# A list of expert blocks made in two parts: 96 full blocks after 52 tiles, the rest and the pads during the expert stage

## The chip, the cores and the metric

The kernel runs on one core of a Trainium2 chip. The metric is the device time of one execution in microseconds; the time of a kernel is the median of its runs.

## The reference, cut to what matters

128 sequences of 64 tokens with 128 features go through a gated cross-attention and then through a mixture of 8 experts, of which each token uses its best two.

```python
x = x + tanh(g_xattn[0]) * cross_attention(layernorm(x), ctx)     # 16 heads of 8, rotary, softmax
xt = layernorm(x).reshape(-1, 128)                                # 8192 tokens
logits = xt @ gate_w.T + gate_b
top_v, top_i = top_k(logits, 2)
h0 = einsum('td,ehd->eth', xt, w0) + b0[:, None, :]               # 8 experts, hidden 256
h1 = einsum('td,ehd->eth', xt, w1) + b1[:, None, :]
out_all = einsum('eth,edh->etd', h0 * silu(h1), w2) + b2[:, None, :]
w = softmax(top_v)
x = x + tanh(g_ffn[0]) * sum(w * out_all[the two chosen experts])
```

With the inputs of the reference the 16384 pairs of token and expert fall on the experts as 1401, 1266, 4381, 1471, 3562, 2468, 1370 and 465; after the first 52 tiles of 128 tokens they stand at 1158, 1012, 3521, 1145, 2983, 1999, 1155 and 339.

## The kernel before, in words

**Attention and routing (steps).** A tile is 128 tokens; there are 64. All engines run one software pipeline: in step s each works on tile s minus a lag that the constants at the top give (SCORE 6, GATE 12, SCATTER 18 and so on). Tiles are ranked in groups of four (ROUTE, PLACE 17): VectorE (DVE) reads the running fill of each expert's region (`base`), makes the row numbers `place_i`, and moves `base` on. GpSimd (POOL) then writes two rows a token, each with its weight and its home slot, into the DRAM tensor `rows_by_expert` with two indirect DMAs a tile (L812), 128 in all. POOL also does a part of the rotary product (`q_part`, L851) and the norm factors, in one program order. ScalarE (ACT) writes `routed` (L729) once the scatter of the tile eight back has landed.

**The block list.** When the last group is ranked DVE turns `base` into a list of 136 blocks of 128 rows in one word each (L1077 to L1117): the row to start at, the expert, and a bit that says whether the ring slot needs another expert's weights. The list is by expert, 11, 10, 35, 12, 28, 20, 11 and 4 blocks, 131 in all, then 5 empty ones. It is computed on all partitions alike, 136 words wide, with intermediate tiles of 128 x 1088.

**The expert stage (laps).** A lap is 8 blocks, one for each slot of a ring; there are 17. SyncE (SP) reads a lap's 8 words into registers (`listed`, L364) and issues for each block a load of its rows (`rows`, L457, 65 KB) and, if the bit is set, of the expert's weights (`wall`, L460, 450 KB). From the second lap on a `rows` load waits until DVE has copied the weights column of the block eight back (`weight_done`), and a `wall` load until the result of the block eight back has its bias (`yb_done`). TensorE (PE) turns the rows (L644) and multiplies (L667, L653), ACT applies silu, DVE multiplies (L1137) and adds the bias (L1146), POOL scatters the result (L885). For block j DVE first copies `home_i` (L1127), and waits before it until the result scatter of block j-8 has landed (`y_out`). In DVE's program order `home_i` of block j comes ahead of L1137 of block j-1 and L1146 of block j-2. PE may run two blocks ahead of DVE.

**What stands between the two.** SP waits for `pad_ready` (the last ranking), writes 8 pads of zero rows behind the experts' rows (L442), and then waits for the list, the experts' weights, every row scatter and the pads before the first load (L445 to L449). POOL's result scatters stand behind all its row scatters. After block 135 a last stage reads the results back (L476) and adds them to `x`.

Of the kernel before, what the change touches and what calls it, by code (L numbers as in the profile page):

```python
# [18 lines left out]
I32 = mybir.dt.int32  # L19
U32 = mybir.dt.uint32  # L20
ALU = mybir.AluOpType
# [3 lines left out]
P = 128  # L25
# [13 lines left out]
NOWHERE = 2 * TOKENS  # L39

# [64 lines left out]
def flamingo_block(nc, a, out):  # L105
    with ExitStack() as ctx:
        def sb(name, shape, dt=F32):
            return ctx.enter_context(nc.sbuf_tensor(name, shape, dt))
# [5 lines left out]
        rows_dram = nc.dram_tensor("rows_by_expert", [E * REGION + P, ROW], F32, kind="Internal").ap()  # L114
        wall_dram = nc.dram_tensor("weights_by_expert", [E * P, WALL], F32, kind="Internal").ap()
# [90 lines left out]
        blk_iota = sb("blk_iota", [P, BLOCKS])  # L206
        passed = sb("passed", [P, BLOCKS, E])
        passed_n = sb("passed_n", [P, BLOCKS, E])
        blk_e = sb("blk_e", [P, BLOCKS])
        blk_first = sb("blk_first", [P, BLOCKS])  # L210
        blk_live = sb("blk_live", [P, BLOCKS])
        blk_rel = sb("blk_rel", [P, BLOCKS])
        blk_row = sb("blk_row", [P, BLOCKS])
        blk_em = sb("blk_em", [P, BLOCKS])
        blk_row_i = sb("blk_row_i", [P, BLOCKS], I32)
        blk_new = sb("blk_new", [P, BLOCKS])
        blk_code = sb("blk_code", [P, BLOCKS])
# [98 lines left out]
        pad_ready = sem("pad_ready")  # L316
        r_in = [sem(f"rows_in{i}") for i in range(8)]
# [51 lines left out]
        def _(sp):  # L369
# [81 lines left out]
            def load_blocks(lap, again):  # L451
                code = listed(mybir.EngineType.SP, blk_row_i, 8 * lap, 8, 16 * E * REGION + 15,
# [324 lines left out]
        def _(pool):  # L777
# [22 lines left out]
            nc.gpsimd.iota(blk_iota[:], [[1, BLOCKS]], base=0, channel_multiplier=0,  # L800
# [410 lines left out]
```

## Time and profile before

| | us |
|---|---|
| median of 3 runs (lowest, highest) | 669.35 (668.56, 670.05) |
| the profiled execution | 670.23 |
| its span | 668.4 |
| DVE finishes the list | 399.5 |
| last row scatter issued by POOL | 408.7 |
| first load of the expert stage issued | 411.9 |
| last `home_i` (block 135) | 620.8 |

Times inside a profile are from the span's start. The profile is of one execution, which took 0.88 us more than the median.

### The profile page before, as it was taken

The page shows a single profiled execution, that of the slowest core. Times are in us where ns is not written, and L with a number is a line of the kernel's source. Part 1 is how long each engine was busy: PE and PEld are TensorE (multiplying, and loading weights), DVE is VectorE, ACT ScalarE, POOL GpSimd, SP SyncE. Part 2 cuts the span into 40 slices and gives each one's busy share as a digit, 9 for nine tenths or more (in the row PEclk, how much of TensorE's full clock was granted, in tenths as well). Part 3 has the DMA queues.
Part 4 walks back from the last instruction along what each step waited for, and adds up shares of the span by engine and source line. Part 5 has one row for each costly group of instructions (what it writes and reads, how often), then busy time and mean ns, then how long its engine had stood idle before and what let it go on. Part 6 is the DMA issues. An engine that isn't in the chain of part 4 may idle for free.

```text
span 668.4 us, 23340 instructions
## 1 busy us (share of the span) xinstructions
PE 546.5 (82%) x6379; PEld 448.3 (67%) x6379; DVE 492.6 (74%) x1863; ACT 441.7 (66%) x1215; POOL 449.9 (67%) x643
## 2 busy tenths in 40 slices
PE   1789999999999999999999301999999999999300
PEld 0456777677677777777766201988999999999300
DVE  6478999999999999999998360555666566656332
ACT  1477888888888888888888200666777677776200
POOL 5542457887888888788887764456666666657465
PEclk9899999999999999999999555899999999999755
DMA  3221212323213232121111023897348837589399
GB/s 100 66 66 51 70 51 64 90 64 84 71 61 86 64 86 66 57 75 55 47 41 41 32 64 99 273 318 255 91 116 292 292 93 223 175 289 306 134 326 316
DMA packets 81050, 86.11 MB, mean 129 GB/s; under 512 B 15932, under 2 KB 65503, under 8 KB 81008
## 3 DMA queue, kind: packets, MB, share of 16 engines
q1 hardware_dynamic: 72304, 68.59, 33.9%
q0 software_dynamic: 8448, 16.93, 7.2%
q8 instruction: 21, 0.34, 0.2%
q14 instruction: 21, 0.17, 0.1%
q10 hardware_dynamic: 256, 0.07, 0.1%
HBM read 92.80 MB, written 25.91 MB: 178 GB/s over the span
## 4 chain that ended last, share of the span: by engine, by line
PE 47%; issue 11%; POOL 10%; DMA 10%; DVE 10%; SPq 7%; ACT 3%; ACTq 1%; DVEq 1%; POOLq 0%
PE ps L667 14%; PE ps L653 7%; PE ps L535 5%; PE ps L595 5%; POOL rows_by_expert L812 4%; PE ps L521 4%; DMA k_bd<-results_by_slot 3%; PE ps L579 3%; DMA rows<-rows_by_expert 3%; DMA rows_by_expert<-routed,place_i 2%; SPq L406 2%; DVE peak L982 2%; PE ps L644 2%; PE ps L568 2%; POOL rstd L832 1%
## 5 line engine op out<-in xcount | busy, mean ns | idle before, releaser
L885 POOL DMA_INDIRECT results_by_slot<-yw,home_i x136 | 133.7, 983 | 84.2 <-DVE home_i L1127 66.9
L812 POOL DMA_INDIRECT rows_by_expert<-routed,place_i x128 | 126.9, 992 | 36.9 <-issue 33.2
L667 PE MATMUL ps<-rows_t,wall 128*128 128x128 f32 x1088 | 145.5, 277 | 0.0
L667 PEld LDWEIGHTS ps<-rows_t,wall 128*128 128x128 f32 x1088 | 134.3, 194 | 0.0
L1137 DVE SCALAR_TENSOR_TENSOR act_t<-ps,wall,silu 128x128 f32<-128x128 f32 x272 | 82.9, 346 | 69.6 <-ACT silu L760 65.2
L760 ACT ACTIVATE silu<-ps,wall 128x128 f32<-128x128 f32 x272 | 85.2, 364 | 55.0 <-PE ps L667 54.9
L535 PEld LDWEIGHTS ps<-ident,probs 128*128 128x128 f32 x512 | 54.6, 141 | 56.3 <-issue 37.5
L698 ACT COPY probs_t<-ps 128x512 f32<-128x512 f32 x128 | 68.9, 589 | 30.6 <-PE ps L535 30.5
L653 PE MATMUL ps<-wall,act_t 128*128 128x128 f32 x544 | 84.1, 277 | 1.4 <-DVE act_t L1137 1.4
L982 DVE TENSOR_REDUCE peak<-ps 128x16 f32<-128x1024 f32 x64 | 77.6, 1213 | 5.4 <-PE ps L521 5.2
L989 DVE TENSOR_TENSOR probs<-ps,peak 128x1024 f32<-128x1024 f32 x64 | 78.4, 1224 | 0.2
L521 PE MATMUL ps<-k_bd,q_rot 64*64 64x512 f32 x512 | 70.6, 621 | 9.2 <-DMA k_bd<-k_rot 4.5
L595 PE MATMUL ps<-turned,kq_by_dim 128*128 128x256 f32 x256 | 73.1, 409 | 2.1 <-ACT turned L702 1.4
L736 ACT ACTIVATE probs<-probs 128x512 f32<-128x512 f32 x128 | 72.9, 617 | 0.7 <-DVE probs L989 0.4
L653 PEld LDWEIGHTS ps<-wall,act_t 128*128 128x128 f32 x544 | 71.9, 192 | 2.1 <-DVE act_t L1137 1.8
L535 PE MATMUL ps<-ident,probs 128*128 128x128 f32 x512 | 70.3, 280 | 3.6 <-ACT probs L736 3.4
L644 PE MATMUL ps<-ident,rows 128*128 128x128 f32 x136 | 38.6, 284 | 30.5 <-DMA rows<-rows_by_expert 30.3
L752 ACT COPY rows_t<-ps 128x128 f32<-128x128 f32 x136 | 35.8, 263 | 31.9 <-PE ps L644 31.8
L766 ACT ACTIVATE yw<-y_sb,weight 128x128 f32<-128x128 f32 x136 | 54.3, 399 | 2.0 <-DVE y_sb L1146 2.0
L702 ACT COPY turned<-ps 128x512 f32<-128x512 f32 x75 | 45.1, 601 | 13.4 <-PE ps L549 9.7
L595 PEld LDWEIGHTS ps<-turned,kq_by_dim 128*128 128x128 f32 x256 | 44.0, 191 | 12.2 <-issue 1.4
L961 DVE TENSOR_TENSOR rope_mul<-ps,by_dim 128x512 f32<-128x512 f32 x64 | 44.1, 689 | 10.4 <-PE ps L595 8.3
(135 smaller groups left out, 1056.9 us busy)
## 6 DMA issues: line engine op xcount, KB each, us to landing
wall<-weights_by_expert SPq DMA_DIRECT2D x136, 450.0 KB
rows<-rows_by_expert SPq DMA_DIRECT2D x136, 65.0 KB
k_bd<-results_by_slot SPq DMA_DIRECT2D x16, 512.0 KB, 5.0
x_sb<-in_x SPq DMA_DIRECT2D x64, 64.0 KB, 2.3
ctx_in<-in_ctx SPq DMA_DIRECT2D x64, 64.0 KB
k_bd<-k_rot SPq DMA_DIRECT2D x256, 16.0 KB
out<-x_sb SPq DMA_DIRECT2D x16, 256.0 KB, 4.4
results_by_slot<-yw,home_i POOLq DMA_INDIRECT x136
```

The costliest lines, as they stand in the source:

```text
L521: last = nc.tensor.matmul(score_ps[64 * b:64 * b + 64, u, :], q_rot[rows_u, n, 2 * h + b, :], k_bd[rows_u, n, :, P * h + 64 * b:P * h + 64 ...
L535: last = nc.tensor.transpose(pt_ps[:, u, j * P:(j + 1) * P], probs[:, r, u, 2 * j:2 * j + 2, :].rearrange("p h k -> p (h k)"), ident[:])
L595: last = nc.tensor.matmul(proj_ps[:, 256 * turn:256 * turn + 256], w[:, turn, :], turned[:, r:r + 2, src, :], start=True, stop=True)
L653: last = nc.tensor.matmul(ps[:, 6 + r, 0:D], act_t[:, r, c, :], wall[:, q, 2 * H + c * D:2 * H + (c + 1) * D], start=(c == 0), stop=(c == 1))
L667: last = nc.tensor.matmul(ps[:, 2 * r + w, c * P:(c + 1) * P], wall[:, q, w * H + c * P:w * H + (c + 1) * P], rows_t[:, r, :], start=True, ...
L736: nc.scalar.activation(v, v, ACT.Exp, scale=SCALE).then_inc(exp_done, 1)
L760: nc.scalar.activation(silu[:, r, c, :], ps[:, 2 * r + 1, c * P:(c + 1) * P], ACT.Silu, bias=wall[:, (k - HIDDEN) % 8, WALL - 2 + c:WALL - ...
L812: nc.gpsimd.indirect_dma_start(out=rows_dram, out_offset=bass.IndirectOffsetOnAxis(ap=place_i[:, r, slot:slot + 1], axis=0), in_=routed[:, ...
L885: nc.gpsimd.indirect_dma_start(out=result_dram, out_offset=bass.IndirectOffsetOnAxis(ap=home_i[:, r, :], axis=0), in_=yw[:, r, :], in_offs ...
L982: nc.vector.tensor_reduce(peak[:, r], v, AX.X, ALU.max).then_inc(peak_done, 1)
L989: nc.vector.tensor_tensor(probs[:, r], v, peak[:, r].unsqueeze(3).to_broadcast([P, 2, 8, S]), ALU.subtract).then_inc(shifted, 1)
L1137: last = nc.vector.scalar_tensor_tensor(act_t[:, r, c, :], ps[:, 2 * r, c * P:(c + 1) * P], wall[:, (k - GLU) % 8, WALL - 4 + c:WALL - 3 + c],
```

## The change

The block list is made in two parts. After `place_i` of tiles 48 to 51 DVE counts the full blocks of each expert and lists the first 96 of them. SP reads that list, waits for the scatters of tiles 0 to 51 alone, and loads the first lap; then it writes the pads and goes on to lap 11. When all tiles are ranked DVE lists the other 40 blocks: of each expert what the first part did not take. SP fetches that list after lap 11.

With the counts above the full blocks after 52 tiles are 9, 7, 27, 8, 23, 15, 9 and 2, so part one takes 9, 7, 27, 8, 23, 15, 7 and 0, and part two has 2, 3, 8, 4, 5, 5, 4 and 4 (35 blocks) and 5 empty ones. The weights are loaded when a slot's expert changes, and in both parts' first lap. Loads of `wall` by lap:

| | laps 0 to 11 | laps 12 to 16 | sum |
|---|---|---|---|
| before | 8 5 6 5 0 0 0 8 4 4 0 0 | 8 0 4 5 7 | 64 |
| changed | 8 7 8 0 0 5 8 3 0 6 2 7 | 8 8 8 8 7 | 93 |

The list now stands one block to a partition (a column of 96 or 40 words). `fetch_words` writes the column to DRAM and reads it back as one row, and SP waits for both.

```diff
+EARLY_TILES = 52
+EARLY = 96
...
+        words_dram = nc.dram_tensor("block_words", [BLOCKS, 1], I32, kind="Internal").ap()
...
-            sp.wait_ge(pad_ready, 1)
-            for quad in (0, 4):
-                for at in listed(mybir.EngineType.SP, pad_i, quad, 4, (E - 1) * REGION + TOKENS):
-                    sp.dma_start(rows_dram[bass.ds(at, P), :], pad_rows[:]).then_inc(pads, 16)
-
-
-            sp.wait_ge(list_ready, 1)
-            sp.wait_ge(w_in2, 48 * E + 16)
-            for q in scat:
-                sp.wait_ge(q, 32 * T // 8)
-            sp.wait_ge(pads, 16 * (E + 1))
+            def fetch_words(part, first, count):
+
+                sp.wait_ge(list_ready, part + 1)
+                sp.dma_start(words_dram[first:first + count, :], blk_word[0:count, part:part + 1]).then_inc(words_in, 16)
+                sp.wait_ge(words_in, 32 * part + 16)
+                sp.dma_start(blk_words[:, first:first + count],
+                             words_dram[first:first + count, :].rearrange("b a -> a b")).then_inc(words_in, 16)
+                sp.wait_ge(words_in, 32 * part + 32)
...
+            fetch_words(0, 0, EARLY)
+            sp.wait_ge(w_in2, 48 * E + 16)
+            for q in range(8):
+                sp.wait_ge(scat[q], 32 * ((EARLY_TILES - 1 - q) // 8 + 1))
             load_blocks(0, False)
-            with sp.Fori(1, BLOCKS // 8) as lap:
+
+            sp.wait_ge(pad_ready, 1)
+            for quad in (0, 4):
+                for at in listed(mybir.EngineType.SP, pad_i, quad, 4, (E - 1) * REGION + TOKENS):
+                    sp.dma_start(rows_dram[bass.ds(at, P), :], pad_rows[:]).then_inc(pads, 16)
+
+            with sp.Fori(1, EARLY // 8) as lap:
+                load_blocks(lap, True)
+            fetch_words(1, EARLY, BLOCKS - EARLY)
+            for q in scat:
+                sp.wait_ge(q, 32 * T // 8)
+            sp.wait_ge(pads, 16 * (E + 1))
+            with sp.Fori(EARLY // 8, BLOCKS // 8) as lap:
                 load_blocks(lap, True)
...
+            def count_blocks(n, edges, counts):
+
+                nc.vector.tensor_tensor(fill[:], base[:], bases[:], ALU.subtract).then_inc(lst, 1)
+                dve.wait_ge(lst, n + 1)
+                nc.vector.tensor_tensor(over[:], fill[:].unsqueeze(2).to_broadcast([P, E, T]),
+                                        edges[:].unsqueeze(1).to_broadcast([P, E, T]), ALU.is_gt).then_inc(lst, 1)
+                dve.wait_ge(lst, n + 2)
+                nc.vector.tensor_reduce(counts[:], over[:], AX.X, ALU.add).then_inc(lst, 1)
+                dve.wait_ge(lst, n + 3)
+                return n + 3
+
+            def list_words(n, counts, weights, first, part):
+
+                src, dst = counts, ends
+                for hop in (1, 2, 4):
...
+                    nc.vector.tensor_tensor(dst[:, hop:E], src[:, hop:E], src[:, 0:E - hop], ALU.add).then_inc(lst, 1)
...
+                for back in range(2):
+                    nc.vector.tensor_scalar(passed[:, back, :], src[:], blk_at[:, back:back + 1], None,
+                                            ALU.is_le).then_inc(lst, 1)
...
+                nc.vector.scalar_tensor_tensor(blk_word[:, part:part + 1], blk_row[:], 16.0, blk_code[:],
+                                               ALU.mult, ALU.add).then_inc(list_ready, 1)
+                return n + 11
...
+                    if isinstance(ii, int) and 4 * g + 4 == EARLY_TILES:
+                        dve.wait_ge(base_s, g + 1)
+                        list_words(count_blocks(0, marks_full, full), full, full, None, 0)
...
+            n = count_blocks(lst_early, marks, blocks_of)
+            nc.vector.tensor_scalar(taken[:], start_e[:], -1.0, float(EARLY), ALU.mult, ALU.add).then_inc(lst, 1)
             dve.wait_ge(lst, n + 1)
...
+            nc.vector.scalar_tensor_tensor(taken[:], taken[:], 0.0, full[:], ALU.max, ALU.min).then_inc(lst, 1)
+            dve.wait_ge(lst, n + 2)
+            nc.vector.tensor_tensor(left[:], blocks_of[:], taken[:], ALU.subtract).then_inc(lst, 1)
...
+            list_words(n + 6, left, weight_e, taken[:, 0:1], 1)
```

What stands in the program's order, first on DVE in step 65, behind the row numbers of tiles 48 to 51. Before, the rotary product of the next step (`rope_mul`) follows at once:

```order
L1068 TENSOR_REDUCE place_f<-place 128x8
L1070 CAST place_i<-place_f 128x8
L961 TENSOR_TENSOR rope_mul<-ps,by_dim 128x512
L982 TENSOR_REDUCE peak<-ps 128x16
L986 MAX top<-logits 128x8
```

Now the first part of the list stands between; the "..." stand for more instructions on one to sixteen elements a partition:

```order
L1158 CAST place_i<-place_f 128x8
L984 TENSOR_TENSOR fill<-base,bases 128x8
L986 TENSOR_TENSOR over<-fill,marks_full 128x512
L989 TENSOR_REDUCE full_blocks<-over 128x8
L997 COPY ends<-full_blocks 128x1
...
L1003 TENSOR_SCALAR passed<-ends,blk_at 128x8 x2
L1006 TENSOR_TENSOR start_e<-ends,full_blocks 128x8
...
L1032 SCALAR_TENSOR_TENSOR blk_word<-blk_row,blk_code 128x1
L1049 TENSOR_TENSOR rope_mul<-ps,by_dim 128x512
```

24 instructions have moved in ahead of `rope_mul`. On SP, between the last weights DMA of the setup and the second lap, it was the pads and then the first loads:

```order
L437 DMA weights_by_expert<-b_cols 128x8x4
L364 TENSOR_LOAD pad_i
L364 ISA x8
L442 ISA
L442 DMA rows_by_expert<-pad_rows 128x130
...
L364 TENSOR_LOAD blk_row_i
L457 ISA
L457 DMA rows<-rows_by_expert 128x130
```

Now two small DMAs and the whole first lap stand ahead of the pads:

```order
L453 DMA weights_by_expert<-b_cols 128x8x4
L458 DMA block_words<-blk_word 96x1
L460 DMA blk_words<-block_words 1x96
L380 TENSOR_LOAD blk_words
L470 ISA
L470 DMA rows<-rows_by_expert 128x130
...
L473 DMA wall<-weights_by_expert 128x900
L380 TENSOR_LOAD pad_i
```

Later on SP, where one loop over laps 1 to 16 ran through, there are now two loops, with the second fetch of words between them:

```order
L487 COMPARE_AND_BRANCH
L458 DMA block_words<-blk_word 40x1
L460 DMA blk_words<-block_words 1x40
L493 UNCONDITIONAL_BRANCH
L493 ISA
L380 TENSOR_LOAD blk_words
```

The loads of lap 12 have moved behind these two DMAs and the waits on them.

## Rows read from the trace of the kernel before

**Rows 1.** The page: span, and the granted clock in 40 slices.
```profile
span 668.4 us, 23340 instructions
...
PEclk9899999999999999999999555899999999999755
```

**Rows 2.** Waits of SP's queue over the span (total, times, longest).
```profile
SPq L364 <- DVE pad_i L1076: 38.2, 1, 38.2
```

**Rows 3.** Timeline of step 65 on DVE and POOL (start, duration).
```profile
347.77 0.69 DVE L961 TENSOR_TENSOR rope_mul<-ps,by_dim 128x512 f32<-128x512 f32 x1
...
349.31 0.73 POOL L851 TENSOR_TENSOR q_part<-rope_mul,qb_tab 128x256 f32<-128x256 f32 x1
```

**Rows 4.** Timeline: DVE makes the list.
```profile
389.63 0.15 DVE L1077 TENSOR_TENSOR fill<-base,bases 128x8 f32<-128x8 f32 x1
...
390.55 0.69 DVE L1083 TENSOR_REDUCE blocks_of<-over 128x8 f32<-128x512 f32 x1
...
391.48 0.15 DVE L1091 COPY ends_b<-ends 128x1 f32<-128x1 f32 x1
...
391.74 0.17 DVE L1091 COPY ends<-ends_b 128x2 f32<-128x2 f32 x1
...
399.21 0.30 DVE L1117 SCALAR_TENSOR_TENSOR blk_row_i<-blk_row,blk_code 128x136 int32<-128x136 f32 x1
```

**Rows 5.** Chain of work: a row scatter, the last one's landing, a late rows load.
```profile
364.51 0.96 POOL rows_by_expert L812
...
408.72 2.29 DMA rows_by_expert<-routed,place_i
...
526.11 5.14 DMA rows<-rows_by_expert
```

**Rows 6.** Timeline of SP: pads, then the first load of some laps.
```profile
391.52 5.44 SPq L442 DMA_DIRECT2D rows_by_expert<-pad_rows  x8
...
462.34 0.34 SPq L457 DMA_DIRECT2D rows<-rows_by_expert  x1
...
473.43 0.34 SPq L457 DMA_DIRECT2D rows<-rows_by_expert  x1
...
496.63 0.34 SPq L457 DMA_DIRECT2D rows<-rows_by_expert  x1
...
509.60 0.34 SPq L457 DMA_DIRECT2D rows<-rows_by_expert  x1
...
556.15 0.34 SPq L457 DMA_DIRECT2D rows<-rows_by_expert  x1
```

**Rows 7.** Timeline of DVE: home_i of blocks 8, 32, 40, 96 and 135.
```profile
429.96 0.14 DVE L1127 CAST home_i<-rows 128x1 int32<-128x1 f32 x1
...
468.72 0.15 DVE L1127 CAST home_i<-rows 128x1 int32<-128x1 f32 x1
...
480.31 0.14 DVE L1127 CAST home_i<-rows 128x1 int32<-128x1 f32 x1
...
563.03 0.14 DVE L1127 CAST home_i<-rows 128x1 int32<-128x1 f32 x1
...
620.84 0.14 DVE L1127 CAST home_i<-rows 128x1 int32<-128x1 f32 x1
```

**Rows 8.** Busy time by stretch: PE, PEld, DVE, ACT, POOL, granted clock, DMA share, GB/s.
```profile
521.55:533.51 11.96, 11.04 (x98) 10.66 (x97) 7.06 (x37) 8.13 (x31) 7.66 (x8) 1.00 0.91 303
...
565.00:569.00 4.00, 4.00 (x37) 3.96 (x37) 2.81 (x14) 2.79 (x12) 2.79 (x3) 1.00 1.02 392
610.00:618.00 8.00, 8.00 (x74) 8.00 (x73) 5.48 (x30) 5.73 (x23) 5.49 (x6) 1.00 1.03 366
```

**Rows 9.** The page: DMA issues, KB each, median us to landing.
```profile
rows_by_expert<-pad_rows SPq DMA_DIRECT2D x9, 65.0 KB, 2.5
```

**Rows 10.** Timeline of PE: the eight hidden products of a block, at both clocks.
```profile
416.49 1.91 PE L667 MATMUL ps<-rows_t,wall 128*128 128x128 f32 x8
...
423.49 1.06 PE L667 MATMUL ps<-rows_t,wall 128*128 128x128 f32 x8
```

More of the change, by code:

```diff
@@ L39 @@
 NOWHERE = 2 * TOKENS
+EARLY_TILES = 52
+EARLY = 96
+assert EARLY_TILES % 4 == 0 and EARLY % 8 == 0
+assert EARLY * P + E * (P - 1) < 2 * EARLY_TILES * P + P
 NORM1, XN, TURN, VALUE, SCORE, PROB, BACK, WO, XN2, GATE, TOP, SCATTER = -3, 0, 1, 3, 6, 7, 8, 9, 11, 12, 13, 18
@@ L205, in flamingo_block @@
         ends_b = sb("ends_b", [P, E])
[L206 to L217, printed above, removed]
+        marks_full = sb("marks_full", [P, T])
+        start_e = sb("start_e", [P, E])
+        full = sb("full_blocks", [P, E])
+        taken = sb("taken", [P, E])
+        left = sb("left", [P, E])
+        weight_e = sb("weight_e", [P, E])
+        blk_at = sb("blk_at", [P, 2])
+        lap_first = sb("lap_first", [P, 1])
+        passed = sb("passed", [P, 2, E])
+        passed_n = sb("passed_n", [P, E])
+        blk_e = sb("blk_e", [P, 2])
+        blk_em = sb("blk_em", [P, 2])
+        blk_before = sb("blk_before", [P, 1])
+        blk_live = sb("blk_live", [P, 1])
+        blk_rel = sb("blk_rel", [P, 1])
+        blk_row = sb("blk_row", [P, 1])
+        blk_new = sb("blk_new", [P, 1])
+        blk_code = sb("blk_code", [P, 1])
+        blk_word = sb("blk_word", [P, 2], I32)
+        blk_words = sb("blk_words", [1, BLOCKS], I32)
         rows = sb("rows", [P, 8, ROW])
@@ L1084, in _ @@
-            dve.wait_ge(lst, 3)
-            nc.vector.tensor_copy(ends[:], blocks_of[:]).then_inc(lst, 1)
-            dve.wait_ge(lst, 4)
-            n = 4
-            src, dst = ends, ends_b
-            for hop in (1, 2, 4):
-                nc.vector.tensor_copy(dst[:, 0:hop], src[:, 0:hop]).then_inc(lst, 1)
-                nc.vector.tensor_tensor(dst[:, hop:E], src[:, hop:E], src[:, 0:E - hop], ALU.add).then_inc(lst, 1)
-                n += 2
-                dve.wait_ge(lst, n)
-                src, dst = dst, src
@@ L1112, in _ @@
-            nc.vector.tensor_tensor(blk_row[:], blk_rel[:], blk_live[:], ALU.mult).then_inc(lst, 1)
-            nc.vector.scalar_tensor_tensor(blk_code[:], blk_em[:], 2.0, blk_new[:], ALU.mult, ALU.add).then_inc(lst, 1)
-            dve.wait_ge(lst, n + 10)
-            nc.vector.scalar_tensor_tensor(blk_row[:], blk_e[:], float(REGION), blk_row[:], ALU.mult, ALU.add).then_inc(lst, 1)
-            dve.wait_ge(lst, n + 11)
-            nc.vector.scalar_tensor_tensor(blk_row_i[:], blk_row[:], 16.0, blk_code[:], ALU.mult, ALU.add).then_inc(list_ready, 1)
+            nc.vector.tensor_tensor(weight_e[:, 0:E - 1], left[:, 0:E - 1], taken[:, 1:E], ALU.subtract).then_inc(lst, 1)
@@ L1120, in block_step @@
+            nc.vector.tensor_copy(weight_e[:, E - 1:E], left[:, E - 1:E]).then_inc(lst, 1)
+            dve.wait_ge(lst, n + 5)
+            nc.vector.tensor_tensor(weight_e[:], weight_e[:], taken[:], ALU.add).then_inc(lst, 1)
+            list_words(n + 6, left, weight_e, taken[:, 0:1], 1)
             def block_step(ii, k):
```

66 lines of the change are left out of this document (42 added, 24 removed).

## The prediction

> **What bounds the kernel now.** I read the page first: in its slices 22 to 24 (368 to 418 us) the granted clock is 0.5, that is 1.2 GHz, and 1.0 (2.4 GHz) on both sides [rows 1]. It is the seam between attention and expert stage. The waits of SP's queue say what SP does there: it waits 38.2 us for `pad_ready`, from about 351 to 389.6 [rows 2], and again until the last row scatter has landed, 2.29 us after the start of its issue at 408.72, so at 411.0 [rows 5]. The chain of work runs through POOL's scatters from 389.5 to there and through nothing else. So POOL bounds the seam, and the list (399.5, [rows 4]) is hidden behind it.
>
> The expert stage is read from `home_i`, once a block. Undisturbed, PE sets the pace: blocks 32 to 40 take 11.59 us (468.72 to 480.31, [rows 7]), 1.45 a block. From block 8 (429.96) to 96 (563.03) 11 laps take 133.1, 5.5 over 11 x 11.6; the excess stands in the laps behind bursts of `wall` loads. From 96 to 135 (620.84) it is 57.8 [rows 7]. SP is close behind: a lap without `wall` loads took it 462.34 to 473.43, 11.09 us, one with eight 496.63 to 509.60, 12.97 [rows 6]. So a `wall` load costs SP 0.235 us, and a lap with more than two is slower on SP than PE's 11.6. What saves it is the lead: the loads of lap 12 begin at 556.15, 6.9 us ahead of `home_i` of block 96 [rows 6, 7].
>
> **The seam after the change.**
> 1. *The first list on DVE.* The trace has its form in the late list: from the start of `fill` to `ends_b` 1.85 us (389.63 to 391.48, [rows 4]), of which one step of 0.21 is gone, 1.64; each hop of two small operations 0.26 (391.48 to 391.74); a dependent small one 0.2, with 0.07 for each that goes along. Three hops 0.8, then six steps of two or three and a last one, 1.95: 4.4 us in all. It stands ahead of `rope_mul` (347.77), and POOL's `q_part` reads that and follows it at 349.31, on the chain [rows 3]. `rope_mul` moves to 352.2 and its result to 352.9, so POOL is 3.6 us late, and with it all its scatters. POOL has nothing to catch up with: what it waits for behind this comes over ACT, PE and DVE from its own work. If POOL had slack the cost would be 0; if none, 4.4. I take 3.6.
> 2. *The first lap.* SP is free at 351 and the list is there at 352.2. Fetch, then the scatters of tile 51, the last of which POOL issues at 364.51 [rows 5], with 3.6 and 2.3 at 370.4. Eight blocks are loaded by 384, while SP only waited before. Their 4.2 MB run beside the row scatters' landings; I take nothing for it, up to 2 us if ACT's wait on them lengthens.
> 3. *The late list.* It loses its wide operations: count 1.64, `taken` to `weight_e` five steps, 1.1, the list part 2.7: 5.4 us instead of 9.9 (389.63 to 399.5, [rows 4]). DVE is then free at 389.63 + 3.6 + 5.4 = 398.6. PE has turned and multiplied the first two blocks by then.
> 4. *The pads.* 5.44 us of issue [rows 6], from about 394 to 399, then lap 1, seven `wall` loads. Block 8's rows are needed no earlier than 416 (step 5), so the pads cost nothing. Without that cover they would cost 5.4.
> 5. *Where the stall goes.* POOL's result scatters still stand behind all row scatters. `home_i` of block 8 waits for the scatter of block 0, which POOL issues one scatter (1.27) after its last row scatter: 408.72 + 3.6 + 1.27 = 413.6, landed 2.3 later, 415.9. Until then DVE can end L1137 of block 6 only. From 398.6 that is seven blocks, 10 us at the fast pace, 20 at the slow one (eight products took 1.91 us at 1.2 GHz and 1.06 at 2.4, [rows 10]; a block then takes up to 2.9). Before, the clock came up between 416.5 and 423.5 [rows 10], within 12 us of the first load, and in the slice from 417.8 it is 0.8 on the mean [rows 1]; so I take some 14 us for the seven blocks, less than the 17 there are, and POOL as the bound. `home_i` of block 8 moves from 429.96 to 415.9: **-14.1**.
>
> **Laps 1 to 11.** PE's pace gives 127.6 us. The `wall` loads come in three bursts (15, 16 and 15 loads, in laps 1 to 2, 5 to 7 and 9 to 11) instead of two (16 in laps 1 to 3, behind lap 0's eight, and 16 in laps 7 to 9). The first burst of before cost 4.0, with no lead at its start (429.96 to 468.72 is 38.8 for three laps of 11.6, [rows 7]), the second the other 1.5. After the change each finds a lead: 3 x 1.4, 4 us. Block 96 would be due at 415.9 + 127.6 + 4 = 547.5, **-15.5** against 563.03.
>
> **The second fetch.** SP has spent 3 x 11.09 + 15 x 0.235 = 36.8 us on laps 9 to 11 where PE needs 34.8, so its lead is 6.9 - 2.0 = 4.9. Then come two DMAs, each waited for. The nearest row for a small one is the pad's, 2.5 us to landing [rows 9]; behind `wall` loads a 65 KB load took 5.14 [rows 5]. I take 4 for the first, 2.5 for the second and 1 for issue and the waits: 7.5. Bounds: 5 (both on an idle queue) and 10 (both like the 5.14). The Trainium skill, DMA: Bandwidth & Descriptors, "Anatomy of one DMA", puts a fixed part of about 2 us on each DMA, mostly the receipt of the write, worst to HBM; by it alone the fetch would be 4 us and the gain 3.5 us larger. The row of 2.5 agrees with it for an idle queue. The first load of lap 12 is issued at 547.5 - 4.9 + 7.5 = 550.1, against 556.15 before: **-6.1** is left, and no lead.
>
> **Laps 12 to 16.** Now 39 `wall` loads instead of 24, so SP's pace counts: 4 x 12.97 = 51.9, lap 16 at 602.0. In it seven loads of 1.5 us, then the rows of block 135 with up to 5.1 to landing: 15.6 to its `home_i`, 617.6 against 620.84. **-3.2.** What follows (47.6 us) is unchanged.
>
> Does DMA carry it? A full lap moves 8 x (460.8 + 66.6 + 65.5) KB = 4.74 MB, five laps without the one load 23.3 MB: 358 GB/s at SP's pace. Behind bursts of `wall` loads it moved 392 GB/s in 565 to 569 and 366 in 610 to 618, both at a DMA share above 1.0, but 303 at 0.91 in 521.55 to 533.51, which makes 333 at full share [rows 8]. The last is nearest in mixture, the others in load; I take 360, no extra cost. At 333 the five laps take 69.9 us instead of 64.9. The same page, "Where 436 GB/s comes from", sets about 358 GB/s for one core on HBM; the rows of 392 and 366 go past it, and by it the laps would take 65 us, as here.
>
> **Sum.** In the profiled execution: 668.4 - 3.2 = 665.2 of span, 670.23 - 3.2 = 667.0 of time. That execution is 0.88 above the median, so against the median: 669.35 - 3.2 = **666.1 us**. A difference of less than 0.2% (1.3 us) is about what this measurement can't tell from none.
>
> **Rivals.**
> - *DMA bound in the last laps.* 39 loads in a row build a queue, each rows load lands 5 us late or more, and the pace is that of 333 GB/s: +5.0, result 671.1, 1.8 slower than before. For it: a rows load took 5.14 us in the middle of a burst of eight, and PE lost 0.9 us in that stretch [rows 5, 8]. Against it: 392 and 366. It turns the sign where DMA gives less than 23.3 MB in 68.1 us, 342 GB/s. This is the rival on the other side. 24%.
> - *The gain at the seam stays.* The fetch takes 5 us, the bursts cost 1, the last rows land in 3.5: -2.5, -3 and -1.6, result 659.0. For it: SP's pace was never slowed by DMA in lap 7. Against it: SP can't do a full lap in less than 12.97, so more than 10 us is out. 16%.
> - *The seam gives less.* The clock stays at 1.2 GHz while PE waits for DVE and then for POOL, so block 8 is reached at about 419 instead of 415.9, or the stall behind it brings the low clock back for a few us: +3, result 669. For it: in the seam before PE's gaps went with 0.5 [rows 1]. Against it: before, the clock came up within the first blocks of the same work. 14%.
> - *The change does nothing at the seam*, because SP comes to the first fetch late: the row of 38.2 us speaks against it; 1%.
> - My forecast, with its own range of 662 to 668: 45%.
>
> **How the numbers follow.** The DMA rival is slower in most of its width (the sign turns at 342 GB/s, and it holds 333 and less): 19 slower, 5 same. The third is 9 same, 5 slower. Faster: 45 + 16 = 61; same 5 + 9 = 14; slower 25 with the last. The range reaches from the second rival's 659 to the first's 671.1 with a fetch of 9 us, 672.6; about 2 in 10 lie outside.
>
> **What would show it.** `home_i` of block 8 near 416 with DVE waiting for a result scatter; POOL's last row scatter near 412; DVE's late list over near 399; the first load of lap 12 near 550; five laps of SP 13 us apart; `home_i` of block 135 near 618. I am wrong if POOL isn't late after step 65, if the fetch is hidden, or if the last laps are more than 13.3 apart.

## The result and the profile after

The changed kernel takes 674.55 us (median of 4 runs, 673.26 to 675.04) against 669.64 for the kernel before on the same chip: a ratio of 1.0073, 95% interval 1.0053 to 1.0092. It is 4.9 us slower. The forecast was 666.1 with a range up to 672.5, so both the sign and the range missed. The profiled execution took 673.26 with a span of 671.5. Against the profiled execution of before (670.23, span 668.4) that is 3.0 us, less than the medians differ, since it is the fastest of its four.

Times of single events come from one profiled execution of each kernel, and these are shifted against one another before the change has any part in it: the `q_part` ahead of the list stands at 338.42 in the kernel before, at 337.40 in the changed one and at 336.18 in the kernel of experiment 2, which is the kernel before up to its list. Where a shift of one or two microseconds matters, stretches inside one execution are compared.

The page first: the low clock of the seam is less deep and over sooner (0.8, 0.6, 0.6 in the slices from 353 to 403 us, where 0.5, 0.5, 0.5, 0.8 stood from 368 to 434, [rows 1]), and a new dip has appeared, 0.8 in the slice from 554. The expert stage now has a stall inside it.

```profile
span 671.5 us, 23383 instructions
...
PEclk9899999999999999999998669999999998999755
```

Step 65 on DVE (start, duration), the counterpart of [rows 3]: the list runs from 346.31 to `blk_word`, and `rope_mul` starts at 350.98.

```profile
346.31 0.16 DVE L984 TENSOR_TENSOR fill<-base,bases 128x8 f32<-128x8 f32 x1
...
350.90 0.16 DVE L1032 SCALAR_TENSOR_TENSOR blk_word<-blk_row,blk_code 128x1 int32<-128x1 f32 x1
350.98 0.69 DVE L1049 TENSOR_TENSOR rope_mul<-ps,by_dim 128x512 f32<-128x512 f32 x1
```

The list costs 4.67 us (350.98 - 346.31), forecast 4.4. On POOL the `q_part` before it starts at 337.40, the next one waits 3.31 us, a norm factor then waits 2.94 us for `mv`, DVE's norm statistics, and at the end stands the last row scatter (L843), with the first result scatter (L916) behind it:

```profile
337.40 0.73 POOL L882 TENSOR_TENSOR q_part<-rope_mul,qb_tab 128x256 f32<-128x256 f32 x1
...
351.75 0.72 POOL L882 TENSOR_TENSOR q_part<-rope_mul,qb_tab 128x256 f32<-128x256 f32 x1 [3.31 <-DVE rope_mul L1049]
...
365.69 0.19 POOL L859 TENSOR_TENSOR neg_mean<-mv,minus_one 128x4 f32<-128x4 f32 x1 [2.94 <-DVE mv L1147]
...
413.36 0.95 POOL L843 DMA_INDIRECT rows_by_expert<-routed,place_i  x1 [0.30 <-issue]
414.62 1.00 POOL L916 DMA_INDIRECT results_by_slot<-yw,home_i  x1 [0.30 <-issue]
```

The kernel before has:

```profile
338.42 0.74 POOL L851 TENSOR_TENSOR q_part<-rope_mul,qb_tab 128x256 f32<-128x256 f32 x1
...
360.72 0.20 POOL L828 TENSOR_TENSOR neg_mean<-mv,minus_one 128x4 f32<-128x4 f32 x1 [0.92 <-DVE mv L1059]
```

From one `q_part` to the next it takes 10.89 us (338.42 to 349.31, [rows 3]), now 14.35. From there to the last row scatter it takes 59.41 (to 408.72, [rows 5]), now 61.61. So POOL loses 3.46 us at step 65 and another 2.2 behind it, 5.7 together. Behind step 65 it waits 0.56 and 2.94 us for `mv`, where the kernel before waits 0.92 once. The last row scatter is only 4.6 us later in the two executions because this one was 1.0 ahead at the start.

The chain of work (start, duration) shows the landing of the result scatter, and later the second fetch:

```profile
414.62 3.81 DMA results_by_slot<-yw,home_i
...
542.88 7.95 DMA block_words<-blk_word
550.85 1.36 DMA blk_words<-block_words
```

The result scatter lands at 418.43 and releases `home_i` of block 8. The second fetch holds SP from 542.88 to the first load of lap 12 at 553.41, 10.5 us, of which writing 40 words of 4 bytes is 7.95.

SP's timeline from step 65 on, to be set beside [rows 6]: first fetch, first lap, pads, lap 1, and then the first loads of laps 12 to 14.

```profile
351.08 0.34 SPq L458 DMA_DIRECT2D block_words<-blk_word  x1
358.26 0.27 SPq L460 DMA_DIRECT2D blk_words<-block_words  x1
373.12 0.38 SPq L470 DMA_DIRECT2D rows<-rows_by_expert  x1
...
397.30 5.76 SPq L485 DMA_DIRECT2D rows_by_expert<-pad_rows  x8
404.17 0.36 SPq L470 DMA_DIRECT2D rows<-rows_by_expert  x1
...
553.41 0.37 SPq L470 DMA_DIRECT2D rows<-rows_by_expert  x1
...
566.92 0.34 SPq L470 DMA_DIRECT2D rows<-rows_by_expert  x1
...
580.23 0.34 SPq L470 DMA_DIRECT2D rows<-rows_by_expert  x1
```

Even the first write of words, with one pad (349.12) and a small DMA of weights (349.75) just ahead of it on SP's queue, took 7.2 us (351.08 to 358.26). That one is hidden, since the first lap waits for scatters until 373.

`home_i` (now L1188) of blocks 8, 95, 96 and 135, beside [rows 7]:

```profile
418.45 0.15 DVE L1188 CAST home_i<-rows 128x1 int32<-128x1 f32 x1 [6.44 <-DMA results_by_slot<-yw,home_i]
...
548.21 0.15 DVE L1188 CAST home_i<-rows 128x1 int32<-128x1 f32 x1 [0.50 <-DMA results_by_slot<-yw,home_i]
...
557.18 0.15 DVE L1188 CAST home_i<-rows 128x1 int32<-128x1 f32 x1
...
622.83 0.15 DVE L1188 CAST home_i<-rows 128x1 int32<-128x1 f32 x1
```

Block 8 is 11.5 us earlier than before (429.96). Block 96 is 8.97 behind block 95, where 1.45 is the pace, and only 5.9 earlier than before (563.03). Block 135 is 2.0 later than before (620.84). The waits between 540 and 625 (total, times, longest) hold one long one of PE, and the windows (PE, PEld, DVE, ACT, POOL, granted clock, DMA share, GB/s) show the hole and a stretch of the last laps:

```profile
PE ps L673 <- DMA rows<-rows_by_expert: 10.1, 8, 7.3
```

```profile
541.00:557.00 16.00, 8.62 (x68) 8.20 (x67) 5.41 (x28) 5.69 (x22) 6.64 (x7) 0.84 0.52 189
...
571.00:585.00 14.00, 13.39 (x113) 12.68 (x114) 8.43 (x42) 9.39 (x35) 7.88 (x9) 1.00 1.02 355
```

PE works 8.6 of the 16 us up to 557.

### The profile page after: what moved, and what is told of

The parts are those of the page before. It is cut to its first block and busy times, and to the rows that moved or that the text cites. A ratio compares the mean times of both kernels' runs of the same rounds, so it can differ in the third digit from the quotient of the medians.

```text
span 671.5 us, 23383 instructions
## 1 busy us (share of the span) xinstructions
PE 556.7 (83%) x6379; PEld 454.6 (68%) x6379; DVE 493.4 (73%) x1895; ACT 442.7 (66%) x1215; POOL 448.8 (67%) x644
## 5 line engine op out<-in xcount | busy, mean ns | idle before, releaser
L916 POOL DMA_INDIRECT results_by_slot<-yw,home_i x136 | 133.6, 982 | 81.8 <-DVE home_i L1188 50.5
L843 POOL DMA_INDIRECT rows_by_expert<-routed,place_i x128 | 126.3, 987 | 37.2 <-issue 33.2
L696 PE MATMUL ps<-rows_t,wall 128*128 128x128 f32 x1088 | 147.9, 280 | 0.1
L696 PEld LDWEIGHTS ps<-rows_t,wall 128*128 128x128 f32 x1088 | 136.4, 197 | 0.5 <-ACT rows_t L781 0.5
L682 PE MATMUL ps<-wall,act_t 128*128 128x128 f32 x544 | 86.1, 282 | 8.8 <-DVE act_t L1198 8.8
L731 ACT COPY turned<-ps 128x512 f32<-128x512 f32 x75 | 45.0, 600 | 13.5 <-PE ps L578 9.6
L673 PE MATMUL ps<-ident,rows 128*128 128x128 f32 x136 | 40.0, 295 | 10.7 <-DMA rows<-rows_by_expert 10.1
L737 ACT COPY v_bd<-ps 64x128 f32<-64x128 f32 x128 | 34.5, 269 | 20.9 <-PE ps L608 18.5
```

The source lines that it names most:

```text
L682: last = nc.tensor.matmul(ps[:, 6 + r, 0:D], act_t[:, r, c, :], wall[:, q, 2 * H + c * D:2 * H + (c + 1) * D], start=(c == 0), stop=(c == 1))
L696: last = nc.tensor.matmul(ps[:, 2 * r + w, c * P:(c + 1) * P], wall[:, q, w * H + c * P:w * H + (c + 1) * P], rows_t[:, r, :], start=True, ...
L843: nc.gpsimd.indirect_dma_start(out=rows_dram, out_offset=bass.IndirectOffsetOnAxis(ap=place_i[:, r, slot:slot + 1], axis=0), in_=routed[:, ...
L916: nc.gpsimd.indirect_dma_start(out=result_dram, out_offset=bass.IndirectOffsetOnAxis(ap=home_i[:, r, :], axis=0), in_=yw[:, r, :], in_offs ...
```

## The experiments

Each ratio is against the kernel before on the same chip, with its 95% interval. `home_i` names the last block's where no block is given. The expert stage ends with it, and some 48 us follow in every kernel.

**1. The second fetch taken off the path.** The 40 words are written before lap 1 and read back behind it, so nothing stands between laps 11 and 12.

```
-with sp.Fori(1, EARLY // 8) as lap:
-    load_blocks(lap, True)
-fetch_words(1, EARLY, BLOCKS - EARLY)
+sp.wait_ge(list_ready, 2)
+sp.dma_start(words_dram[EARLY:BLOCKS, :], blk_word[0:BLOCKS - EARLY, 1:2]).then_inc(words_in, 16)
+load_blocks(1, True)
+sp.wait_ge(words_in, 48)
+sp.dma_start(blk_words[:, EARLY:BLOCKS], words_dram[EARLY:BLOCKS, :]...).then_inc(words_in, 16)
+with sp.Fori(2, EARLY // 8) as lap:
+    load_blocks(lap, True)
+sp.wait_ge(words_in, 64)
```

> The changed kernel, but part two's words are sent to DRAM before lap 1 and read back after it, so nothing is waited for ahead of lap 12. Theory A (the loss stands in the second fetch: 10.5 us from its issue to the first load of lap 12, 7.5 of them uncovered on PE): block 96 near 549.7 instead of 557.2, the last laps at the same 13.3 us, so the whole ends 8 to 10 us earlier, at 665 to 667 by the median. Rival B (DMA is the bound of laps 12 to 16 and would take back an earlier start): home_i of block 135 stays within 2 us of 622.8 and the time at 672 to 675. Rival C (the fetch done earlier only moves its cost to the seam): block 8 later than 421.

Measured 666.61 us, ratio 0.9953 (0.9937 to 0.9969). Against the changed kernel's 674.55 that is 7.9 us. SP's timeline has the first load of lap 12 at 549.62, 3.8 earlier than the changed kernel. DVE's timeline has blocks 8, 96 and 135 at:

```profile
420.40 0.15 DVE L1194 CAST home_i<-rows 128x1 int32<-128x1 f32 x1 [7.22 <-DMA results_by_slot<-yw,home_i]
...
554.86 0.15 DVE L1194 CAST home_i<-rows 128x1 int32<-128x1 f32 x1
...
619.02 0.14 DVE L1194 CAST home_i<-rows 128x1 int32<-128x1 f32 x1
```

The time is where it was expected, block 96 is not: it was expected near 549.7. This profiled execution took 669.03 us, the slowest of its seven and 2.4 above their median, so its rows stand late. Block 8 came 1.95 us later than in the changed kernel, 1.25 of it behind the `q_part` ahead of the list (338.10 here, 337.40 there), with the first result scatter landing after 4.98 us instead of 3.81. So a part of the fetch's cost did move to the seam, as rival C had it. Block 96 is still 2.3 earlier. The fetch between laps 11 and 12 turned a gain into a loss: without it there the change is 2.7 us faster than before.

**2. The `wall` loads of the last laps, in the kernel before.**

```
+nc.vector.memset(blk_new[:, 96:BLOCKS], 1.0).then_inc(lst, 1)
```

> The kernel before with the weight bit set for all of blocks 96 to 135: 40 loads in laps 12 to 16 instead of 24, nothing else changed. It prices the extra loads alone, with SP's lead of 6.9 us at lap 12. Theory A (laps at 13.3 us once the lead is used): lap 16 begins at 609 instead of 604.5 and the kernel is 4 to 5 us slower. Rival (PE's pace hides them because of the lead): within 1 us of before. Rival (DMA bound, as at 333 GB/s): 8 us or more slower.

Measured 672.35 us, ratio 1.0048 (1.0031 to 1.0066), 3.0 us slower than the kernel before, where 4 to 5 were expected. On SP's timeline the first load of lap 12 is issued at 552.95. The laps are 12.96, 13.11, 12.95 and 13.22 apart. `home_i` of block 96 is at 559.82 and that of block 135 at 622.26, 62.4 us apart where the kernel before took 57.8. So five full laps cost 4.6 us in this stretch and 3.0 by the medians; the difference stays open. Both rivals, within 1 us and 8 us or more, are out. The changed kernel's laps are 13.2 to 13.5 apart, a little slower still.

**3. The early list alone, in the kernel before.** The same 24 operations on DVE at the same place; their result is used by nothing.

```
                     nc.vector.tensor_copy(place_i[:, tiles, :], place_f[:]).then_inc(place_i_s, 1)
+                    if isinstance(ii, int) and 4 * g + 4 == 52:
+                        dve.wait_ge(base_s, g + 1)
+                        early_list()
```

> The kernel before with the 24 DVE instructions of the first list in step 65, their result unused. It prices the list alone. Theory A (POOL is the bound of the seam and has no slack against DVE in step 65): q_part waits 3.3 us, every later row scatter and the end are 3 to 4 us later. Rival (the delay is absorbed by waits behind it): under 1.3 us.

Measured 675.25 us, ratio 1.0076 (1.0049 to 1.0102): 5.9 us for an insertion of 4.5 (346.05 to 350.54 on DVE's timeline), where 3 to 4 were expected. POOL's timeline:

```profile
351.31 0.72 POOL L858 TENSOR_TENSOR q_part<-rope_mul,qb_tab 128x256 f32<-128x256 f32 x1 [3.63 <-DVE rope_mul L1002]
...
413.41 0.96 POOL L819 DMA_INDIRECT rows_by_expert<-routed,place_i  x1 [0.30 <-issue]
```

And `home_i` of block 8 on DVE's, 429.96 before [rows 7]:

```profile
437.08 0.15 DVE L1171 CAST home_i<-rows 128x1 int32<-128x1 f32 x1
```

From the `q_part` ahead of the list (336.69 here) to the last row scatter it takes 76.7 us, where the kernel before takes 70.3 (338.42 to 408.72) and the kernel of experiment 2 takes 70.1 (336.18 to 406.29). So the list costs POOL 6.4 us, not 3.6, and alone as much as the whole change does. In this kernel's chain block 8 waits for its rows load, issued at 429.21 behind eight `wall` loads and 5.88 us long.

**4. What the write of words costs by itself.** Behind the last store of the changed kernel SP issues eight small DMAs, each waited for, in two rounds. One execution of this kernel was taken.

```
+for again in range(2):
+    for dst, src in (
+            (words_probe[0:96, 0:1], blk_word[0:96, 0:1]),
+            (words_probe[0:40, 0:1], blk_word[0:40, 0:1]),
+            (words_probe[0:8, 0:1], blk_word[0:8, 0:1]),
+            (words_apart[0:96, 0:1], blk_word[0:96, 0:1]),
+            (words_apart[0:96, 0:128], probe_rows[0:96, :]),
+            (words_probe[0:96, 0:1].rearrange("b a -> a b"), blk_words[:, 0:96]),
+            (probe_col[0:96, 0:1], blk_word[0:96, 0:1]),
+            (probe_row[:, 0:96], words_probe[0:96, 0:1].rearrange("b a -> a b"))):
+        probe(n, dst, src)
+        n += 1
```

> The changed kernel with 16 small DMAs behind its last store, each waited for, in two rounds of eight: 96, 40 and 8 words of 4 bytes, one from each partition, to one DRAM row; 96 such words to DRAM places 512 bytes apart; 96 rows of 512 bytes; 96 words from one partition to DRAM; 96 words of 4 bytes from SBUF to SBUF; 96 words read back from DRAM. Theory A (many 4-byte writes into the same few DRAM lines wait for each other): the first two 7 to 8 us, 8 words less, 512 bytes apart and whole rows near 2 to 3 us. Rival B (any 4-byte write to DRAM is slow, wherever it goes): apart also 7 us, rows of 512 bytes 2 to 3. Rival C (the column of 96 partitions is slow to read): SBUF to SBUF also near 7.

The timeline of SP in the first round. From one start to the next is the time of issue, transfer, receipt and wait. The next two starts are 690.99 and 692.14, which opens the second round.

```profile
672.19 0.35 SPq L531 DMA_DIRECT2D probe_words<-blk_word  x1
...
678.77 0.34 SPq L531 DMA_DIRECT2D probe_words<-blk_word  x1
...
684.10 0.27 SPq L531 DMA_DIRECT2D probe_words<-blk_word  x1
...
685.24 0.31 SPq L531 DMA_DIRECT2D probe_apart<-blk_word  x1
...
686.61 0.31 SPq L531 DMA_DIRECT2D probe_apart<-probe_rows  x1
...
688.11 0.23 SPq L531 DMA_DIRECT2D probe_words<-blk_words  x1
...
689.17 0.64 SPq L531 DMA_DIRECT2D probe_col<-blk_word  x1
```

| what | round 1, us | round 2, us |
|---|---|---|
| 96 words from 96 partitions, side by side in DRAM | 6.58 | 6.14 |
| 40 words, the same way | 5.33 | 5.26 |
| 8 words, the same way | 1.14 | 1.15 |
| 96 words from 96 partitions, 512 B apart in DRAM | 1.37 | 1.37 |
| 96 rows of 512 B | 1.50 | 1.48 |
| 96 words out of one partition, side by side | 1.06 | 1.07 |
| 96 words from 96 partitions to another SBUF column | 1.82 | 1.74 |
| 96 words read back into one partition | 1.15 | - |

The time does not come from the number of words (96 of them take 1.37 us when apart) or from their bytes (512 B each take 1.50). Nor is it the column of 96 partitions that is slow to read: to another SBUF column it takes 1.82. What is slow is many partitions writing 4 bytes each beside one another in DRAM, as theory A had it. That these writes wait for one another there is the likely reason, but no run looks inside a write. The Trainium skill, DMA: Bandwidth & Descriptors, "Specifications", says that transfers under 512 B are done as read-modify-write. Both spacings of the 96 words fall under it, so by that rule alone they would cost the same. The trace has 6.58 against 1.37 us, so beside the size it is decisive where the words lie.

**5. The words 512 B apart, in the changed kernel.**

```
-words_dram = nc.dram_tensor("block_words", [BLOCKS, 1], I32, kind="Internal").ap()
+words_dram = nc.dram_tensor("block_words", [BLOCKS, P], I32, kind="Internal").ap()
...
-sp.dma_start(words_dram[first:first + count, :], blk_word[0:count, part:part + 1]).then_inc(words_in, 16)
+sp.dma_start(words_dram[first:first + count, 0:1], blk_word[0:count, part:part + 1], ...).then_inc(words_in, 16)
```

> The changed kernel with one thing altered: the words are written to DRAM places 512 bytes apart and read back from there, both fetches where they were. The probe had such a write at 1.4 us where the dense one took 6.1 to 6.6. Theory A (the dense write is what the second fetch costs): from its issue to the first load of lap 12 about 4 us instead of 10.5, and the time 5 to 7 us under the changed kernel's 674.6, at 668 to 670. Rival (any wait at that place costs the same because the lead is lost to the drain of earlier loads): 673 or more.

Measured 671.83 us, ratio 1.0035 (1.0021 to 1.0049), 2.7 less than the changed kernel. The direction is as expected, the size about half. The chain says why:

```profile
544.39 4.98 DMA block_words<-blk_word
549.39 2.23 DMA blk_words<-block_words
...
552.83 1.92 DMA rows<-rows_by_expert
```

On an idle queue 96 such words take 1.37 us; here 40 take 4.98. What differs is what was issued ahead: SP's last DMA before the fetch is a 450 KB `wall` load. That this is the cause is argued, since no run has the fetch at this place without these loads. So of the 10.5 us of the second fetch 2.1 go away when the words lie apart, and 8.4 stay (544.39 to 552.83), most of them in the two DMAs, 4.98 and 2.23. The slow write and the wait behind the loads overlap: 5.3 adjacent on an idle queue, 5.0 apart behind the loads, 7.95 adjacent behind the loads.

**6. Fewer blocks listed early, more tiles ranked first.** Three kernels with the hoist of experiment 1, only two laps in part one (16 blocks), and the list made after 52, 56 or 60 tiles. The later it is made, the fewer of POOL's scatters stand behind it.

```
-EARLY_TILES = 52
-EARLY = 96
+EARLY_TILES = 56
+EARLY = 16
```

> The hoisted variant with 16 blocks in part one instead of 96, still listed after 52 tiles. Wall loads by lap: 8 7 8 5 0 0 0 8 4 4 0 0 8 0 4 5 7, 68 in all, like before but for the first laps. Theory A (what is left of the loss in the hoisted variant is the 25 extra loads in laps 12 to 16 and the bursts): seam as in the hoisted variant, block 8 near 420, then the 191 us of before to block 135, and a time of 659 to 661. Rival (the seam's gain is lost in laps 2 and 3, where 20 loads stand in a row): 664 or more.

> As the 16-block variant after 52 tiles, but listed after 56, in step 69, where DVE has less to do. Theory A (the list delays the seam by what DVE has to do behind it): the delay of 5.5 us of the row scatters falls to 1 to 4 and the time to 656 to 659. Rival (the list costs the same 5 us at any step until the scatters end): as after 52 tiles.

> The same listed after 60 tiles, in step 73, where DVE waits for PE 2.7 us and POOL runs ahead. Theory A: no delay of the row scatters at all; the loads of lap 0 begin near 399 when tile 59 has landed, PE has 14 us for seven blocks before block 8 is let go near 414, and the time is 653 to 656. Rival (seven blocks at the low clock do not fit into that time): block 8 at 418 or later and 657 to 660.

| list after | time, us | ratio | last row scatter | `home_i` block 8 | block 135 |
|---|---|---|---|---|---|
| 52 tiles | 667.66 | 0.9960 (0.9943 to 0.9977) | 414.07 | 422.36 | 618.25 |
| 56 tiles | 665.03 | 0.9923 (0.9903 to 0.9944) | 410.39 | 421.13 | 617.00 |
| 60 tiles | 675.32 | 1.0090 (1.0055 to 1.0125) | 407.51 | 429.98 | 626.90 |

The last row scatter does come earlier with 56 and 60 tiles, but block 8 hardly gains with 56, and with 60 it falls back to before's place. In the 56 kernel the chain shows where it is lost: the first result scatter took 9.46 us to land, where 3.81 stood in the changed kernel.

```profile
405.63 0.47 SPq L488
...
410.39 0.95 POOL rows_by_expert L847
411.65 9.46 DMA results_by_slot<-yw,home_i
```

The write of 120 words side by side went out at 405.63, ahead of lap 1's loads and of this scatter. Experiment 7 tests whether it is the cause. In the 60 kernel the pads and lap 1 stand behind a first lap that itself starts at 398.54, on SP's timeline:

```profile
398.54 0.38 SPq L470 DMA_DIRECT2D rows<-rows_by_expert  x1
...
411.68 6.23 SPq L485 DMA_DIRECT2D rows_by_expert<-pad_rows  x8
...
419.90 0.38 SPq L470 DMA_DIRECT2D rows<-rows_by_expert  x1
```

Lap 1's first load goes out at 419.90, 15.7 us later than in the changed kernel. With 56 tiles there was cover for the pads, with 60 none. With 52 tiles the read back falls between laps 1 and 2, where SP has no lead: it took from 426.03 to 430.93, and block 24 came 15.4 us behind block 16 (435.24 to 450.60) where PE's pace is 11.6. All three missed what was expected of them, by some 7, 6 and 20 us in the order of the table. POOL's side had been counted and SP's left out. With 52 tiles the named rival held (the gain is lost in laps 2 and 3).

**7. The words apart, with 56 tiles.** The first of these has only the spacing of experiment 5 on top of the 56 kernel. The second also has three laps in part one, and its read back is waited for behind lap 2. The third, with 60 tiles, issues the pads and the write of words before the first lap.

```
+load_blocks(2, True)
 sp.wait_ge(words_in, 64)
```

> The 16-block variant after 56 tiles with the words 512 bytes apart in DRAM, nothing else. In the dense form the 120 words stood ahead of block 8's rows and of block 0's result scatter, which took 9 to 10 us to land. Theory A (the dense write holds up everything behind it on the same DMA engines): those landings fall to 3 to 4 us, block 8 moves from 421.1 to about 415 and the time from 665.0 to 657 to 661. Rival (the landings are long because of lap 1's wall loads): block 8 within 1.5 us of 421 and 664 or more.

> The same with 24 blocks in part one and the wait for the read-back behind lap 2: 7 more wall loads in laps 3 and 4, but no wait in SP's queue at the seam. Theory A (what is lost in laps 2 and 3 is SP's missing lead, of which the read-back's wait of 5 us is a part): 1 to 4 us under the 16-block form. Rival (the extra loads cost as much as the wait): within 1 us of it or above.

> The first list after 60 tiles, the pads and the words of part two ahead of lap 0 (SP waits there for tile 59 anyway), words apart. In the form with the pads behind lap 0 block 8 came at 430, because its rows stood behind lap 0's issue, the pads and the dense words. Theory A: pads end at 397, lap 0 is issued from 399 to 411, lap 1 behind it, block 8 at 415 to 418 and the time 657 to 661. Rival (after 60 tiles lap 0 simply starts too late, PE reaches block 8 at 421 or later): 663 or more.

| kernel | time, us | ratio | `home_i` block 8 | block 135 |
|---|---|---|---|---|
| 56 tiles, 16 blocks, apart | 661.19 | 0.9873 (0.9854 to 0.9893) | 414.87 | 612.19 |
| 56 tiles, 24 blocks, apart | 657.99 | 0.9838 (0.9815 to 0.9861) | 414.54 | 607.04 |
| 60 tiles, 16 blocks, pads first | 664.34 | 0.9923 (0.9905 to 0.9941) | 419.53 | 615.85 |

The spacing alone gives 3.8 us here (665.03 to 661.19), and block 8 moves by 6.3, from 421.13 to 414.87, of which 1.5 stand already in the last row scatter (410.39 and 408.86). The rival, that the landings are long because of lap 1's `wall` loads, is out. The same spacing gave 2.7 us at lap 12; here it acts through the DMAs behind the write. The kernel with 24 blocks is the fastest of the study, 11.3 us below the kernel before and 16.6 below the change as made (across chips, each against its own runs of the kernel before: 0.9838 and 1.0073). Its chain:

```profile
408.95 0.96 POOL rows_by_expert L852
410.21 3.58 DMA results_by_slot<-yw,home_i
```

Its last row scatter stands where the kernel before had it (408.72, [rows 5]), and `home_i` of block 8 is 15.4 us earlier. The list after 56 tiles costs POOL next to nothing: from the `q_part` of step 65 to the last row scatter it takes 59.5 us (349.42 to 408.95), where the kernel before takes 59.4. The traces show a reason. That `q_part` is the last of 32, and here it runs ahead of the list, which starts at 365.08; behind the list POOL waits for DVE once, 1.14 us for `mv`. After 52 tiles the list stands ahead of it, and POOL waits 3.31, 0.56 and 2.94 us for DVE, 6.8 in all, against 0.92 in the kernel before.

The first kernel came out at the edge of what was expected (657 to 661), the second within it, the third 3 us above it. The third's list of part one needs 60 tiles' scatters, so its first lap starts only at 401.18, block 0 reaches `home_i` at 403.60, and POOL waits 3.55 us for DVE before its first result scatter:

```profile
413.81 1.00 POOL L924 DMA_INDIRECT results_by_slot<-yw,home_i  x1 [3.55 <-DVE home_i L1196]
```

**8. Half of each `wall` load in the last laps.** It separates the number of loads on SP from the bytes on the DMA engines. The blocks of these laps compute with other weights, so what is stored is not the reference's result.

```
-with sp.Fori(EARLY // 8, BLOCKS // 8) as lap:
-    load_blocks(lap, True)
+with sp.Fori(EARLY // 8, BLOCKS // 8) as lap:
+    load_blocks(lap, True, WALL // 2)
```

> The changed kernel, but the wall loads of laps 12 to 16 bring only the first half of the columns, so these blocks compute with other weights; the issue on SP is the same. Theory A (SP's issue bounds these laps, 12.97 us each): laps 13.0 to 13.2 us and a gain of 1 to 3 us over the changed kernel, from rows that land sooner. Rival (DMA throughput bounds them): laps below 12.6 us and 5 us or more gained.

Measured 673.59 us, ratio 1.0060 (1.0041 to 1.0079). That is 1.0 us under the changed kernel, but the intervals of the two overlap, so it is not shown to be a gain. A window of its last laps and two of its lap starts on SP:

```profile
571.00:585.00 14.00, 13.67 (x112) 12.65 (x112) 8.57 (x45) 9.68 (x36) 8.43 (x9) 1.00 0.78 210
```

```profile
569.24 0.34 SPq L470 DMA_DIRECT2D rows<-rows_by_expert  x1
...
582.49 0.34 SPq L470 DMA_DIRECT2D rows<-rows_by_expert  x1
```

It moves 210 GB/s at a DMA share of 0.78 where the changed kernel moves 355 at 1.02, and its lap is 13.25 us against 13.31 (566.92 to 580.23). With 40% fewer bytes moved the pace is the same, and PE, which takes 11.6 us for a lap, is not what sets it. SP's queue is hardly ever waiting: in the changed kernel it waits 2.2 us in all between 556 and 610. SP's issue sets the pace of the last laps, not DMA: the rival "DMA bound in the last laps" is refuted, though its time, 671.1, was the nearest of the rivals to the result.

## Why the prediction was wrong

Reconciled at `home_i` of block 135, from the forecast's 617.6 to the measured 622.83, in the profiled executions. These explain 6.3 of the 8.4 us between the forecast and the median; the other 2.2 are what the profiled executions lie above (0.88, before) and below (1.3, after) their medians, and a shift of 1.0 us between the two stood already before the list ran.

- **The early list on DVE.** Forecast 4.4 us, measured 4.67. Right.
- **What it costs POOL.** Forecast 3.6, measured 5.7 from the `q_part` ahead of the list to the last row scatter (75.96 us against 70.30). Mis-sized by 2.1: 3.5 at step 65 as forecast, and 2.2 more in later waits for DVE's `mv`, which the forecast had put at nothing, since it took POOL to wait only for its own work. Experiment 3, where nothing else is changed, shows 6.4 there and 5.9 us at the end. In the times of the two executions 1.0 of it is hidden, since the one of the changed kernel was that much ahead before the list; that is luck.
- **The landing of the first result scatter.** Forecast 2.3 us, taken from an execution of before in which SP's queue was empty then; measured 3.81, with lap 1's loads beside it. Mis-sized by 1.5. So block 8 (2.1 + 1.5 - 1.0) stands at 418.45 instead of 415.9, -11.5 instead of -14.1. The mechanism was right: DVE waits 6.44 us for exactly this scatter.
- **Pads, first lap, late list.** The pads (5.76 us of issue from 397.30), the first lap (373 to 385) and the late list (395.59 to 401.06, 2.5 us later than forecast and as long) are hidden, as forecast.
- **Laps 1 to 11.** Forecast 131.6 us from block 8 to where block 96 was due; measured 548.21 + 1.45 - 418.45 = 131.2. Right.
- **The second fetch.** This is the step that failed, the largest of the mis-sized terms: "I take 4 for the first, 2.5 for the second and 1 for issue and the waits: 7.5." It measured 7.95 for the first, 1.36 for the second and 1.2 for the rest, 10.5 us, just above the bound of 10. The mechanism, a wait that SP's lead does not cover, was right. The price was read from the rows of a 65 KB load and of a pad, whose pieces are 520 B a row, and not from a write of 4 bytes per partition, which the trace of before did not have. Experiments 4 and 5 split it: 5.3 us for 40 such words on an idle queue, and 5.0 for 40 words apart behind the `wall` loads. The Trainium skill, DMA: Bandwidth & Descriptors, "Anatomy of one DMA", gives its fixed part of about 2 us for DMAs that GpSimd issues. By it alone the forecast put the fetch at 4 us. Here SP's small DMAs to and from DRAM took 1.06 to 1.5 us on an idle queue (adjacent words of many partitions excepted), and the fetch 10.5. The first load of lap 12 goes out at 553.41 instead of 550.1, +3.3: that is 3.0 from the fetch and 0.3 from all ahead of it, where the seam's loss is nearly made up by SP's larger lead (6.8 us instead of 4.9). Without the fetch on the path the change is faster than before (experiment 1).
- **Laps 12 to 16.** Forecast 4 x 12.97, measured 13.51, 13.31, 13.20 and 13.22, +1.3; the last lap took 16.2 instead of 15.6, +0.6. That SP and not DMA sets this pace was right (experiment 8). Of the 0.3 a lap above 12.97, 0.2 stand between a lap's last `wall` load and the next lap's first load (1.77 us from 578.46, 1.56 from 508.04 in the kernel before); why is open, and with half the bytes the laps were no shorter (13.2 to 13.5).
- **Behind block 135.** Forecast unchanged; the rest of the span grew by 1.1 us (47.56 to 48.67). Nothing was changed there, and in the other kernels it lies between 47.2 and 48.9, so this is as much as executions differ.

The sum: 617.6 + 3.3 + 1.3 + 0.6 = 622.8, and with 1.1 behind it 6.3 us above the forecast's span of 665.2, which is the 671.5 measured. The gain of 11.5 us at block 8, of which 1.0 is the shift between the two executions, is spent on the fetch and on the lost lead (-5.9 left at block 96), then on the full last laps (+2.0 at block 135). The list's own price is already inside the 11.5. By size the mis-sized terms on the path are 3.0 for the fetch, 1.3 and 0.6 for the last laps; what the list and the landing cost more at block 8 was made up before lap 12. The forecast gave 25% to a slower kernel, all but 1% of it through DMA and the clock. No rival had the fetch itself above 10 us, which was the one price with no row near it.

## What to carry to other kernels

When an edit adds a DMA whose form the trace does not hold (here 4 bytes from each of many partitions), the nearest row by size is not a bound: measure the form alone or put the transfer where nothing waits for it, and keep single words of different partitions far apart in DRAM or gather them in one partition first. An operation put on an engine that feeds the bounding one can cost more than its own length there (5.7 us for 4.7 after 52 tiles) or next to nothing (after 56), so count what the bounding engine still reads from it behind that place. Such work belongs late, but no later than the next engine's cover allows: SP's issue of the next lap needs its own. With the list after 56 tiles, 24 blocks in it, the words apart and their read back waited for behind lap 2, the same idea gave -11.3 us instead of +4.9.

## What the runs showed of the hardware

- 40 and 96 words of 4 bytes, each from a partition of its own to adjacent places in DRAM, take 5.3 and 6.1 to 6.6 us on an idle queue (one execution, two rounds); 8 words take 1.15; 96 words 512 B apart take 1.37, and 96 out of one partition 1.07.
- Such a write delays the DMAs behind it, those of another queue too: with a write of 120 adjacent words at 405.63, POOL's result scatter issued at 411.65 landed after 9.46 us. With the words apart and nothing else changed, block 8 came 6.3 us earlier, 4.75 behind the start of the first result scatter (410.12 to 414.87) instead of 9.48 (411.65 to 421.13).
- A write of 40 words that lie apart took 4.98 us behind `wall` loads of 450 KB, against 1.37 for 96 of them with nothing ahead.
- `wall` loads of half the columns cost SP the same: 13.25 us a lap against 13.31.
